# A graph attention layer and three graph convolutions on one core: q kept on chip, pair sums moved to VectorE, zeros and scatters moved

## What was changed

q stays in SBUF, in the tile that holds x: each node tile's q overwrites its x, and x is loaded again behind the last q product. As a window of 128 rows of q lies across two node tiles, each edge tile's q rows now take two one-hot products (two one-hot matrices, shifted by 128, made by ScalarE), and TensorE reads the number of the node tile into a register itself. The pair sums are made on VectorE by one instruction per edge tile, which compares a broadcast row of keys with a column of keys, multiplies by a broadcast row of weights and sums; ScalarE's queue loads both rows, 8 edge tiles at a time. GpSimd's queue writes 31 blocks of zeros (61 before) in the table stage, and SyncE's queue writes the other 60 (30 before, on ScalarE's queue) in blocks 1 to 30 of the attention. The scatters begin at block 32, eight to a block (160 in the loop); 48 follow the last gather, then comes the addition to x, then the other 112.

```diff
-SB = 17
+KT = 8
+KR = 3
+SB = 32
+SPB = 8
+SY = 48
...
-    q_tab = nc.dram_tensor("q_tab", (NW, D), F32, kind="Internal").ap()
...
+        kew = big[:, 0:KR * 2 * KT * P].rearrange("p (a k e) -> p a k e", a=KR, k=2)
...
+        ZW = KB * 512 // 4
+        zero = stage[:, :, :, :].rearrange("p a r f -> p (a r f)")[:, TPB * P:TPB * P + ZW]
+        ZT = 31
...
+        def load_blocks(engine, t):
+
+            return nc.values_load_multi_w_load_instructions(
+                base_row[32:33, bass.ds(t, GRP)], engines=[engine], min_val=0, max_val=NT - 2,
...
-                sp.dma_start(q_tab[bass.ds(n * P, P), :], qkv[:, par, 0, :]).then_inc(q_saved[par], 16)
             for n in range(NT):
                 save(n, n // 2, n % 2, n < 2)
                 if 1 <= n <= EG:
                     save_edges(n - 1)
-
-            sp.wait_ge(masks_ready, 2)
-            sp.dma_start(q_tab[NP_:NW, :], oh[:, 0, 0, :]).then_inc(zeros_saved, 16)
+                if n == QSTEP - 1:
+                    for a in range(2):
+                        sp.wait_ge(edge_saved[a], edges_saved(a, EG))
+                    sp.dma_start(base_row[32:33, :], blk_d[0:ET].rearrange("(a t) -> a t", a=1)).then_inc(blk_in, 16)
...
+                    sp.wait_ge(ohT_ready, 2 * NG * (b - 1))
                 sp.dma_start(relb[:, par, :], rel_d[bass.ds(b * (TPB * P), TPB * P)].rearrange("(a n) -> a n", a=1)
                              .to_broadcast([P, TPB * P])).then_inc(rel_in[par], 16)
-                for g in range(NG):
-                    firsts = load_starts(mybir.EngineType.SP, b * TPB + g * GRP)
-                    if g == 2 and not peeled:
-
-                        sp.wait_ge(logit_turned, b)
-                    elif not (b == 0):
-                        sp.wait_ge(q_done, NG * (b - 1) + g + 1)
-                    for s in range(GRP):
-                        sp.dma_start(qwin[:, g * GRP + s, :], q_tab[bass.ds(firsts[s], P), :]).then_inc(qwin_in[g], 16)
-                    if g == 2:
-                        sp.dma_start(negs[:, par, 0, :], negf_d[bass.ds(b * P, P), :]).then_inc(neg_in[par], 16)
-                        sp.dma_start(negs[:, par, 1, :], negb_d[bass.ds(b * P, P), :]).then_inc(neg_in[par], 16)
+                if not peeled:
+                    sp.wait_ge(logit_turned, b)
+                sp.dma_start(negs[:, par, 0, :], negf_d[bass.ds(b * P, P), :]).then_inc(neg_in[par], 16)
+                sp.dma_start(negs[:, par, 1, :], negb_d[bass.ds(b * P, P), :]).then_inc(neg_in[par], 16)
+                if b == 1:
+                    sp.wait_ge(zero_set, 2)
+                if b >= 1:
+                    for z in range(ZT + ZB * (b - 1), min(NBLK, ZT + ZB * b)):
+                        sp.dma_start(a_flat[z, :, :].rearrange("p (a f) -> p a f", a=4),
+                                     zero.rearrange("p (a f) -> p a f", a=1).to_broadcast([P, 4, ZW])).then_inc(a_rest_zeroed, 16)
             each_step(0, NB, feed)
 
-
-            sp.wait_ge(vw_ready, NG * (max(b for b in range(NB) if b % 3 == 2) + 1))
-            sp.dma_start(xr[:, 0:2 * TPB, :], x[0:2 * TPB * P, :].rearrange("(i p) f -> p i f", p=P)).then_inc(x_in, 16)
+            sp.wait_ge(q_done, NG * NB)
...
                     if b >= SB:
-                        scatter(NG * (b - SB) + g)
+                        for k in range(SPB // NG):
+                            scatter(SPB * (b - SB) + k * NG + g)
                     if b >= 3:
                         pool.wait_ge(vw_ready, NG * (b - 3) + g + 1)
                         pool.sem_inc(gathers_begun, 1)
...
                          .then_inc(kv_land[b % 3][g], 16)
             for b in range(NB):
                 gather(b)
-            for t in range(NG * (NB - SB), T1):
+            for t in range(SPB * (NB - SB), min(T1, SPB * (NB - SB) + SY)):
                 scatter(t)
 
 
             pool.wait_ge(y_set, 1)
             G.tensor_tensor(xr[:, :, :], xr[:, :, :], lnw[:, 1:2, :].to_broadcast([P, NT, D]), ALU.add).then_inc(xb_ready, 1)
+            for t in range(SPB * (NB - SB) + SY, T1):
+                scatter(t)
...
-                S.activation(qkv[:, par, :, :], bank[2][:, 0:3 * D].rearrange("p (k f) -> p k f", k=3), ACT.Copy)\
+                S.activation(xr[:, n, :], bank[2][:, 0:D], ACT.Copy).then_inc(q_ready, 1)
+                S.activation(qkv[:, par, :, :], bank[2][:, D:3 * D].rearrange("p (k f) -> p k f", k=2), ACT.Copy)\
...
+            def load_keys(c):
+
+                if c == 0:
+                    act.wait_ge(edge_rows, EG)
+                    act.wait_ge(edge_cols, EG)
+                    for a in range(2):
+                        act.wait_ge(edge_saved[a], edges_saved(a, EG))
+                if c >= KR:
+                    act.wait_ge(tot_added, KT * (c - KR + 1))
+                for k, rows in enumerate((key_d, ew)):
+                    act.dma_start(kew[:, c % KR, k, :], rows[c * KT * P:(c + 1) * KT * P].rearrange("(a e) -> a e", a=1)
+                                  .to_broadcast([P, KT * P])).then_inc(kew_in[c % KR], 16)
...
-                al.link(S.activation(ohT[:, g % 2, :], relb[:, par, g * GRP * P:(g + 1) * GRP * P], ACT.Abs, scale=-1.0,
-                                     bias=iota_p[:, 0:1]))
-                S.activation(ohT[:, g % 2, :], ohT[:, g % 2, :], ACT.Relu, scale=-1.0, bias=epsc[:, 1:2]).then_inc(ohT_ready, 1)
+                for k in range(2):
+                    al.inc(S.activation(ohT[k][:, g % 2, :], relb[:, par, g * GRP * P:(g + 1) * GRP * P], ACT.Abs, scale=-1.0,
+                                        bias=iota_p[:, k:k + 1]))
+                for k in range(2):
+                    al.wait(1 - k)
+                    S.activation(ohT[k][:, g % 2, :], ohT[k][:, g % 2, :], ACT.Relu, scale=-1.0, bias=epsc[:, 1:2])\
+                     .then_inc(ohT_ready, 1)
...
-            def turn_keys(q):
-
-                pe.wait_ge(key_ready, GRP * q // P + 1)
-                pe.wait_ge(edge_cols, EG)
-                if q:
-                    pe.wait_ge(eq_ready, q)
-                for s in range(GRP):
-                    last = M.transpose(bank[7][:, s * P:(s + 1) * P],
-                                       key[:, GRP * q + s:GRP * q + s + 1].to_broadcast([P, P]), ident[:, :])
-                last.then_inc(key_turned, 1)
-
-            def sum_keys(q):
-
-                pe.wait_ge(eq_ready, q + 1)
-                if q >= 2:
-                    pe.wait_ge(tot_added, q - 1)
-                else:
-                    pe.wait_ge(cell_ready, 1)
-                for s in range(GRP):
-                    last = M.matmul(bank[1 + 2 * (q % 2)][:, s:s + 1], eq[:, q % 2, s, :], ew_c[:, GRP * q + s:GRP * q + s + 1],
-                                    start=True, stop=True)
-                last.then_inc(tot_done, 1)
...
             def q_rows(b, i, g):
 
-                pe.wait_ge(ohT_ready, NG * b + g + 1)
-                pe.wait_ge(qwin_in[g], 64 * (b + 1))
+                blocks = load_blocks(mybir.EngineType.PE, b * TPB + g * GRP)
+                pe.wait_ge(ohT_ready, 2 * (NG * b + g + 1))
                 if not (NG * b + g < 2):
                     pe.wait_ge(logit_done, NG * b + g - 1)
                 for s in range(GRP):
-                    last = M.matmul(bank[g % 2][:, s * D:(s + 1) * D], ohT[:, g % 2, s * P:(s + 1) * P],
-                                    qwin[:, g * GRP + s, :], start=True, stop=True)
+                    for k in range(2):
+                        last = M.matmul(bank[g % 2][:, s * D:(s + 1) * D], ohT[k][:, g % 2, s * P:(s + 1) * P],
+                                        xr[:, k:NT - 1 + k, :][:, bass.ds(blocks[s], 1), :].rearrange("p a f -> p (a f)"),
+                                        start=k == 0, stop=k == 1)
                 last.then_inc(q_done, 1)
...
-            def match_keys(q):
-
-                dve.wait_ge(key_turned, q + 1)
-                if q >= 2:
-                    dve.wait_ge(tot_done, q - 1)
-                V.tensor_tensor(eq[:, q % 2, :, :], bank[7][:, :].rearrange("p (s e) -> p s e", s=GRP),
-                                key[:, GRP * q:GRP * (q + 1)].rearrange("p (s a) -> p s a", a=1).to_broadcast([P, GRP, P]),
-                                ALU.is_equal).then_inc(eq_ready, 1)
-
-            def add_totals(q):
-
-                dve.wait_ge(tot_done, q + 1)
-                V.tensor_copy(tot[:, GRP * q:GRP * (q + 1)], bank[1 + 2 * (q % 2)][:, 0:GRP]).then_inc(tot_added, 1)
+            def add_totals(c):
+
+                dve.wait_ge(kew_in[c % KR], 32 * (c // KR + 1))
+                if c:
+                    dve.wait_ge(tot_added, KT * c)
+                for s in range(KT):
+                    t = c * KT + s
+                    V.scalar_tensor_tensor(out=same[:, s, :], in0=kew[:, c % KR, 0, s * P:(s + 1) * P],
+                                           scalar=key[:, t:t + 1], in1=kew[:, c % KR, 1, s * P:(s + 1) * P],
```

(106 more changed lines are left out.)

37 lines of the change are left out of this document (11 added, 26 removed).

## The computation

```python
# layer 0: typed projections, attention over the edges of each destination
k, q, v = (_typed_linear(x, W, ntype) for W in (Wk, Wq, Wv))     # a W for each of 4 node types
kw = _typed_rel(k[src], rel_att, etype)                          # 6 edge types
a = (kw * q[dst]).sum(-1) * rel_pri.T[etype] / sqrt(16)
m = _typed_rel(v[src], rel_msg, etype)
attn = segment_softmax(a, dst)
h = segment_sum(m * attn, dst)
h = _typed_linear(h, Wa, ntype) * gate + x * (1 - gate)
x = layernorm(x + layernorm(x + h))
# layer 1: three graph convolutions, batch norm behind each, relu behind the first two
norm = dinv[src] * ew * dinv[dst]
agg = segment_sum((h @ W)[src] * norm, dst)                      # the edges are the same three times
```

## The kernel as it stood

| What | Value |
|---|---|
| time, median of 3 runs | 4505.61 us (4501.09 to 4509.4) |
| profiled execution: its time / span | 4512.08 us / 4510.3 us |
| busy over the span | PE 3479.3, DVE 2379.0, ACT 900.6, POOL 2626.3 us |
| 100 to 300 us (table stage) | PE busy 137 of 200, DVE 63, ACT 26; DMA share 0.78, 299 GB/s; granted clock 0.82 |
| 1200 to 1700 us (attention) | PE busy 318 of 500, DVE 357, ACT 276, POOL 381; DMA share 0.53, 151 GB/s; clock 0.75 |
| 2100 to 2150 us | POOL busy 36 of 50; PE and DVE 0 |
| key turns L740, key sums L752 (PE) | 320 at 280 ns, 640 at 241 ns |
| key matches L1044 (DVE) | 80 at 692 ns |
| q rows L838 (PE) | 1664 at 310 ns, 255.9 us |
| one-hots for q, L595 and L597 (ACT) | 712 and 722 ns each, four of each per block |
| products of window sums L1406 (DVE), a 128x128 scalar_tensor_tensor | 8 in 2.16 us |
| dense products of the convolutions, L997 (PE) | 1693.9 us |

### One profiled run, no edit

The page is one execution under the profiler, slowest core; times in us unless marked ns, Lnnn a source line. Parts: engine busy times, 40 slices in busy tenths (PEclk is TensorE's granted clock), DMA queues, the critical chain, the costliest instruction groups (busy, mean ns, idle before and its releaser), DMA issues.

```text
span 4510.3 us, 56344 instructions
## 1 busy us (share of the span) xinstructions
PE 3479.3 (77%) x16302; PEld 2387.8 (53%) x16302; DVE 2379.0 (53%) x7762; ACT 900.6 (20%) x2048; POOL 2626.3 (58%) x2767
## 2 busy tenths in 40 slices
PE   2688856666666666663099999969999978999993
PEld 2577755666665565651055555545555545555552
DVE  2333336667777777774245544455544444554446
ACT  0111124555555555531100000000000000000001
POOL 0000036556777777777447677746777764767772
PEclk8799977777877777777599999979999989999996
DMA  7777757776555555420168788858788867878881
GB/s 261 271 312 305 298 187 272 269 272 198 159 143 157 146 151 152 144 71 1 65 240 299 288 297 302 300 173 308 293 294 296 302 232 256 295 289 297 296 295 49
DMA packets 367669, 1041.17 MB, mean 231 GB/s; under 512 B 77923, under 2 KB 250264, under 8 KB 324610
## 3 DMA queue, kind: packets, MB, share of 16 engines
q1 hardware_dynamic: 251090, 660.52, 40.7%
q0 software_dynamic: 108112, 321.99, 21.2%
q10 hardware_dynamic: 8160, 55.05, 3.2%
HBM read 808.64 MB, written 228.66 MB: 230 GB/s over the span
## 4 chain that ended last, share of the span: by engine, by line
PE 45%; DVE 3%; POOL 1%; issue 1%; DMA 0%; ACT 0%; POOLq 0%; DVEq 0%
PE bank L997 36%; PE bank L969 7%; POOL stage L523 1%; PE bank L1002 1%; DVE nodes L1535 1%; DVE sums L1534 1%; DVE xr L1463 0%; DVE sums L1465 0%; DVE xr L1556 0%; PE bank L981 0%; DMA stage<-h_tab,earr 0%; DVE nodes L1553 0%; DVE sums L1550 0%; PE bank L1015 0%; DVE sums L1503 0%
## 5 line engine op out<-in xcount | busy, mean ns | idle before, releaser
L523 POOL DMA_INDIRECT stage<-h_tab,earr x1536 | 1452.7, 946 | 778.3 <-issue 361.9
L997 PE MATMUL bank<-arena,xr 128*128 128x512 f32 (+1 forms) x3822 | 1693.9, 590 | 9.1 <-DVE xr L1463 9.1
L997 PEld LDWEIGHTS bank<-arena,xr 128*128 128x128 f32 x3822 | 697.8, 191 | 722.2 <-issue 712.6
L1503 DVE TENSOR_TENSOR sums<-sums,bank 128x128 f32 x1536 | 435.6, 284 | 781.1 <-PE bank L969 776.3
L500 POOL DMA_INDIRECT arena<-kv_tab,idxr x560 | 539.9, 964 | 301.7 <-issue 167.8
L1474 DVE TENSOR_SCALAR oh<-iota_j,earr 128x128 f32<-128x128 f32 x1536 | 586.7, 385 | 90.6 <-DVE sums L1494 43.1
L969 PEld LDWEIGHTS bank<-oh,stage 128*128 128x128 f32 x3072 | 408.9, 196 | 236.1 <-issue 190.3
L969 PE MATMUL bank<-oh,stage 128*128 128x128 f32 x3072 | 421.5, 282 | 51.8 <-DMA stage<-h_tab,earr 41.8
L665 ACT ACTIVATE rs<-mv,epsc 128x49 f32<-128x49 f32 (+1 forms) x6 | 1.9, 317 | 2241.2 <-DVE mv L1537 2015.4
L838 PE MATMUL bank<-arena 128*128 128x128 f32 x1664 | 255.9, 310 | 190.1 <-issue 99.1
L481 POOL DMA_INDIRECT a_tab<-tot,cell x320 | 320.9, 1003 | 100.2 <-issue 100.2
(11 more groups left out here) (216 smaller groups left out, 3228.4 us busy)
## 6 DMA issues: line engine op xcount, KB each, us to landing
arena<-a_tab SPq DMA_DIRECT2D x273, 1792.0 KB
a_tab<-sums POOLq DMA_DIRECT2D x61, 1792.0 KB, 9.3
a_tab<-arena ACTq DMA_DIRECT2D x30, 1792.0 KB
arena<-q_tab SPq DMA_DIRECT2D x832, 64.0 KB
kv_tab<-stage SPq DMA_DIRECT2D x48, 768.0 KB, 4.7
arena<-rel_d SPq DMA_DIRECT2D x52, 512.0 KB, 5.0
stage<-h_tab,earr POOLq DMA_INDIRECT x1536
h_tab<-xr SPq DMA_DIRECT2D x36, 256.0 KB
```

The source lines that it names most:

```text
L523: G.indirect_dma_start(gring[:, (q % NG) * GRP + s, :], None, h_tab[l], bass.IndirectOffsetOnAxis(src_i[:, t:t + 1], 0)).then_inc(row_land ...
L997: mm = M.matmul(o_[:, 0:cw], xr[:, n, :], abuf[B % NBUF][:, n % KB, 0:cw], start=n == 0, stop=n == NT - 1)
L1503: V.tensor_tensor(w_, w_, bank[q % NG][:, s * P:(s + 1) * P], ALU.add).then_inc(win_added, 1)
```

## Expected

Scatters were to bound the convolutions' start, GpSimd's 24 operations the late attention blocks. Tail -85, attention +35 and tables -25 us sum to -75 us: 4430 us predicted, range 4340 to 4520 us, faster 0.78.

## Timing with the edit

The edit saved 2.2% of the run time.

The changed kernel takes 4406.51 us (median of 4 runs, 4402.57 to 4410.1), the kernel before, timed beside it, 4507.5 us: ratio 0.9777, 95% interval 0.976 to 0.9794, about 101 us less.

A forecast was written before the change was run, and what follows sets the result against it.

The forecast's parts named there:

- The tail: Last gather to convolutions: 48 scatters before the addition, 112 beside the norms; convolutions still start on scatters; 85 us saved.
- The tables: Table stage: ScalarE's waits for q's saves and TensorE's key work go, VectorE's work grows; 0.6 us a table, 25 us saved.
- The attention: Attention blocks: 24.3 us for 32 blocks, 30.6 us for the last 20; 1390 against about 1355 us, 35 us lost.
- the price of the doubled q products: Early attention blocks on TensorE: about 5 us more of q products a block, while the 6.5 us wait before them goes.
- 1355 us: The prediction's attention time for the kernel before, set against 1390 us for the changed kernel.
- The strongest way to the other side: Attention blocks without scatters take 28 us on TensorE, 118 us more over 32 blocks; time near 4550 us; slower 0.16.

## Looking back

### Why the prediction was right, and where its sum was off

**The outcome and its main cause.** Forecast were 4430 us, faster, between 4340 and 4520 us; measured were 4406.5 us, 101 us less than before. The main cause is the order on GpSimd: the addition to x used to stand behind all 320 scatters, and the layer norms behind the addition. With that order alone changed in the old kernel, it took 4446.2 us in place of 4507.3; with it alone undone in the new kernel, 4465.4 us in place of 4406.5. That is 59 to 61 of the 101 us.

**The tail: right.** The prediction counted 85 us saved between the last gather and the convolutions, because 112 scatters would run beside the norms and end last. Measured from the last gather to the last dense product it is 86.2 us, of which the order brings the 59 to 61 us. The rest goes with 20 scatters fewer behind the last gather: at 1.27 us each that is 25 us, and with the old amounts of scatters the changed kernel's tail was 25.5 us longer. As forecast, the convolutions still start on the scatters: TensorE waits 29.3 us for the first blocks of the dense matrix.

**The tables: the number about right, the reason only in part.** Forecast were 25 us, from 0.6 us a table that was not worked out; measured are 21.8 us at the first gather. ScalarE's 312 us of waiting for q's saves vanished, but a table still takes 10.24 us (the one looked at), since VectorE's sums lie between its copies and the mask that TensorE waits for. With the sums left out, the first gather came at 513.1 us in place of 598.7, and the kernel took 4325.7 us. The work that left TensorE thus came back as a wait of TensorE. The forecast held the DMA traffic to be nearly unchanged, which in sum it was (143 MB before from 100 to 600 us, 134 MB after from 100 to 590). But this is two large terms that cancel: 30 blocks of zeros left the stage, and loads of keys and weights came. With the 61 blocks of zeros of before left in the table stage of the changed kernel, its first gather came at 647.3 us, 26.8 us later than before. So in these runs the tables got shorter only because zeros moved away, which the forecast gave no term, and that its number came out so near is in part luck.

**The attention: the direction was wrong.** The prediction took 24.3 us for a block with 16 gathers and 30.6 us for one with 24 operations, and counted 35 us lost. Measured are 22.5 and 30.7 us, and the loss is nil (1334.4 us between first and last gather, before 1335.1). The step that failed is the price of the doubled q products. They were put at 5 us a block on TensorE at the old time per product; they took 1.8 us more (7.8 against 6.0 us). TensorE's wait before them, 6.5 us a block, vanished as forecast, and the old price hung on that wait: in one block of the old kernel four products right behind it took 2.04 us at a granted clock of 0.50, and eight that had none ahead of them 1.95 us at 1.00. Over the stretch the clock rose from 0.72 to 0.87. That this price accounts for all of the difference between 24.3 and 22.5 us a block is an inference; no run changed it alone. The term was also set against 1355 us, although the starts of the gathers give 1335 us; by its own block times it should have been a loss of about 55 us, and the whole sum about 4450 us.

**The strongest way to the other side did not come.** Register reads and doubled products were to make an early block take 28 us on TensorE. In 12 early blocks TensorE's weight loads waited 1.2 us for issue ahead of these products, and the register operations for the addresses took 46 ns each on its weight-load queue.

**What the other 40 us are.** With the old amounts of zeros and scatters, but q on chip, the new pair sums and the early addition, the kernel took 4407.3 us, and the old kernel with the early addition 4446.2 us. These 39 us are 68 us gained in the attention, where early blocks no longer wait for windows of q, and 2 us behind it, less 31 us lost in the tables. But it was not q's place in DRAM alone that made the blocks wait. With all zeros written in the table stage and q still in DRAM, an early block took 20.3 us in place of 25.6, the wait before the q products fell from 6.5 to 2.0 us a block, and the kernel took 4444.0 us, though its tables ended some 32 us later. With that and the early addition together the old kernel took 4390.8 us, so two small edits brought at least what the whole change brought. The zeros were issued on ScalarE's queue and the windows on SyncE's; even so SyncE took 5.17 us to issue four windows in one block with zeros, and 1.88 us in one without. The Trainium skill, "DMA: Bandwidth & Descriptors", section "Issuing engines are not separate DMA queues", says that DMAs of either engine end up on the same 16 DMA engines and interleave; these numbers and the 6.5 us against 2.0 us agree. How the 39 us split stays open between q on chip, the new pair sums and the queue of the zeros, which moved to SyncE: no run had one of them with the others as before.

### What to carry to other kernels

An instruction that others wait for can stand behind a long queue of work that nobody needs yet: find the engine that idles, follow its wait to that instruction, and ask what precedes it on its own engine. Before data is moved on chip because its loads land late, see what else uses the DMA engines just then: moving the bulk transfer to another stage may do the same with fewer edits. Work taken from a busy engine and given to an idle one still costs time if it stands between two steps of a chain that runs through both.

### What the runs showed of the hardware that was not expected

More products on TensorE cost less than their old price: twice the q products took 7.8 us a block where the single ones had taken 6.0 us, since the wait of 6.5 us ahead of them was gone and the granted clock of the stretch rose from 0.72 to 0.87. The reverse came in the tables, where an idle stretch made the products behind it dearer. In the changed kernel's table TensorE idles 2.7 us behind the pair sums, and this is the table in windows (busy us and instructions of PE, PEld, DVE, ACT and POOL, then granted clock, DMA share and GB/s):

```profile
311.20:314.10 2.90, 0.21 (x1) 0.00 (x0) 2.86 (x18) 0.60 (x1) 0.53 (x1) 1.00 0.54 153
314.10:316.50 2.40, 2.39 (x11) 2.39 (x12) 0.00 (x0) 0.60 (x1) 0.00 (x0) 0.50 0.91 217
316.50:318.80 2.30, 2.30 (x19) 2.30 (x18) 0.00 (x0) 0.00 (x0) 0.00 (x0) 0.77 1.03 416
318.80:321.40 2.60, 2.60 (x11) 1.44 (x9) 1.27 (x2) 0.55 (x2) 0.00 (x0) 1.00 1.02 436
```

Without the pair sums TensorE idles 0.53 us there, and the granted clock stays at 1.00:

```profile
304.70:307.90 3.20, 2.67 (x23) 2.47 (x23) 0.67 (x3) 1.19 (x2) 0.53 (x1) 1.00 0.56 161
307.90:311.10 3.20, 3.20 (x16) 2.04 (x15) 1.26 (x2) 0.55 (x2) 0.00 (x0) 1.00 0.92 268
```

Behind the idle stretch the clock is granted at 0.50, which is the level of 1.2 GHz, and four transposes take 1.11 us in place of 0.66, the eight matmul records behind them 1.91 us in place of 1.06. So in the two tables looked at 2.2 us of sums (eight, one every 0.27 us) made a table 3.8 us longer, 10.24 us in place of 6.46. The slower products are no matter of one table: over 42 tables of each kernel those same matmul records took 417 ns in the mean with the sums and 320 ns without. The whole stage gained less by leaving the sums out, 85.6 us or 2.1 us a table, since saves then held VectorE's copies. The Trainium skill, "TensorE: Matmul & The Clock Gate", section "Part 1: The HAM clock gate", says that the throttled clock is the default and that activity releases it; these rows agree.
